# The state's product of a 1,024-step recurrence as four column groups, with a shorter filler product

## The edit

The state's product is issued as four products of 32 output channels each. Product m takes 32 of the 128 columns of `VT` as its weights and writes partitions 32m to 32m + 31 of the bank. All four read the same state, and the last signals `pre2`. The 384-column filler becomes one of 256 columns in both kinds of step.

```diff
-        WARM, WARM_PIECE = (512, 384), (384,)
+        WARM, WARM_PIECE = (512, 256), (256,)
...
                 for w in range(WW):
                     pe.wait_ge(y2, WW * r + w + 1)
-                    mm(bank[w // 16][:, (w % 16) * B:(w % 16 + 1) * B], VT[:, :], YS[:, (w - 1) % WW, :],
-                       start=False, stop=True, skip_group_check=True).then_inc(pre2, 1)
+                    for m in range(4):
+                        last = mm(bank[w // 16][32 * m:32 * m + 32, (w % 16) * B:(w % 16 + 1) * B],
+                                  VT[:, 32 * m:32 * m + 32], YS[:, (w - 1) % WW, :],
+                                  start=False, stop=True, skip_group_check=True)
+                    last.then_inc(pre2, 1)
```

## What the kernel has to compute

```python
def _L1_ffn_ref(x, W, V, gamma, beta):      # x: 32 images x 1024 pixels x 128 channels
    B, T, H = (x.shape[0], x.shape[1], W.shape[0])
    Wx = jnp.einsum('bti,hi->bth', x, W)
    ...                                     # batch norm over all images and pixels
    Vt = V.T
    def step(yt, wx_t):
        yt = jax.nn.sigmoid(wx_t + yt @ Vt)
        return (yt, yt)
    y0 = jnp.zeros((B, H), dtype=Wx.dtype)
    _, ys = jax.lax.scan(step, y0, jnp.swapaxes(Wx, 0, 1))
    return jnp.swapaxes(ys, 0, 1)
```

## Where the time went without the edit

| what | us or share |
|---|---|
| time, median of 3 runs (lowest to highest) | 4070.49 (4065.54 to 4071.11) |
| profiled execution, its time / its span | 4067.71 / 4066.0 |
| PE busy / weight loads busy (PEld) | 3938.3 (97%) / 3194.4 (79%) |
| state's product, L968: matmuls / weight loads, 2,048 of each | 412.3 / 315.1 |
| fillers, L955, matmuls, 1,546 | 459.9 |
| sigmoid, L539, 1,024 | 201.8 |
| L968, L955 and L951 in the chain that ended last | 7%, 7% and 4% of the span |

### Profiler output for the unedited kernel

How to read it: one execution, slowest core, us unless ns; L and a number is a source line. 1 busy time by engine, 2 the same in 40 slices (tenths; PEclk the granted TensorE clock), 3 DMA queues, 4 the chain that set the end, 5 groups by cost and what they waited for, 6 DMA issues and landing times.

```text
span 4066.0 us, 177778 instructions
## 1 busy us (share of the span) xinstructions
PE 3938.3 (97%) x64922; PEld 3194.4 (79%) x64922; DVE 2471.7 (61%) x10709; ACT 1441.1 (35%) x5316; POOL 1364.2 (34%) x3105
## 2 busy tenths in 40 slices
PE   5799999999999999999999999999999969999998
PEld 4578888888888888888888888888888856666665
DVE  7677777777777777777777777777777721111111
ACT  7533333333333333333333333333333312222222
POOL 5324444444444444444444444444444420000000
PEclk8899999999999999999999999999999969999999
DMA  4200000000000000000000000000000001111111
GB/s 155 55 7 11 11 10 11 10 10 11 10 11 10 10 11 10 11 10 10 15 11 11 10 10 11 10 11 10 10 11 10 7 24 41 46 41 46 41 46 52
DMA packets 218878, 87.89 MB, mean 22 GB/s; under 512 B 139953, under 2 KB 205905, under 8 KB 218705
## 3 DMA queue, kind: packets, MB, share of 16 engines
q1 hardware_dynamic: 215168, 83.91, 8.0%
q10 hardware_dynamic: 3664, 3.37, 0.3%
HBM read 53.70 MB, written 33.55 MB: 21 GB/s over the span
## 4 chain that ended last, share of the span: by engine, by line
PE 93%; DVE 3%; issue 2%; POOL 1%; ACT 1%; ACTq 0%; DVEq 0%; POOLq 0%
PE bank L829 25%; PE bank L887 12%; PE bank L817 11%; PE bank L880 8%; PE bank L955 7%; PE bank L968 7%; PE bank L848 7%; PE bank L951 4%; PE bank L859 3%; PE bank L922 3%; PE bank L868 2%; PE bank L907 1%; PE bank L853 1%; DVE STX L560 1%; PE bank L929 1%
## 5 line engine op out<-in xcount | busy, mean ns | idle before, releaser
L829 PE MATMUL bank<-WHH,H 128*32 128x128 f32 x32768 | 1107.7, 276 | 8.7 <-DVE H L622 8.6
L829 PEld LDWEIGHTS bank<-WHH,H 128*32 128x32 f32 x32768 | 832.8, 109 | 216.1 <-issue 93.0
L817 PE MATMUL bank<-WIH,INP 128*32 128x128 f32 x16384 | 635.5, 273 | 1.5 <-DVE INP L657 1.5
L487 ACT ACTIVATE HTOK<-bank 128x128 f32<-128x128 f32 x1024 | 279.3, 273 | 788.6 <-PE bank L829 777.2
L646 DVE SCALAR_TENSOR_TENSOR ACC<-bank,GR,ACC 128x128 f32<-128x128 f32 x1792 | 549.2, 343 | 2.0 <-ACT ACC L494 1.4
L968 PEld LDWEIGHTS bank<-Y,VT 128*128 128x128 f32 x2048 | 315.1, 191 | 249.9 <-ACT Y L539 249.9
L817 PEld LDWEIGHTS bank<-WIH,INP 128*32 128x32 f32 x16384 | 468.8, 110 | 1.8 <-DVE INP L657 1.8
L955 PE MATMUL bank<-INP 128*128 128x384 bf16 (+1 forms) x1546 | 459.9, 354 | 0.5 <-DVE ACC L741 0.5
L745 DVE TENSOR_SCALAR bank<-INP,SH 128x512 f32<-128x512 f32 x66 | 49.7, 754 | 621.8 <-ACT Y L539 620.6
L968 PE MATMUL bank<-Y,VT 128*128 128x32 f32 x2048 | 412.3, 284 | 0.9 <-ACT Y L539 0.9
L539 ACT ACTIVATE Y<-bank 128x32 f32<-128x32 f32 x1024 | 201.8, 197 | 521.0 <-PE bank L968 521.0
(11 more groups left out here) (143 smaller groups left out, 7289.3 us busy)
## 6 DMA issues: line engine op xcount, KB each, us to landing
CI<-in_x SPq DMA_DIRECT2D x64, 256.0 KB, 2.8
XR<-in_x SPq DMA_DIRECT2D x32, 512.0 KB, 5.3
lt_rows<-LC SPq DMA_DIRECT2D x256, 64.0 KB, 1.6
XR<-lt_rows SPq DMA_DIRECT2D x32, 512.0 KB, 3.2
out<-X SPq DMA_DIRECT2D x8, 2048.0 KB, 8.7
WHH<-in_w_hhT ACTq DMA_DIRECT2D x1, 1024.0 KB
X<-in_conv_w ACTq DMA_DIRECT2D x1, 576.0 KB
WIH<-in_w_ihT ACTq DMA_DIRECT2D x1, 512.0 KB
```

The source lines that it names most:

```text
L487: nc.scalar.activation(HTOK[:, :], bPRE[t % 2][:, 0:128], ACT.Tanh).then_inc(tanh_done, 1)
L817: mm(pre[B * j:B * j + B, 0:128].rearrange("p (k i) -> p k i", k=KH), INP[:, par, k, t * B:(t + 1) * B], of_group(WIH[:, k, :], j), start= ...
L829: last = mm(bPRE[t % 2][B * j:B * j + B, 0:128].rearrange("p (k i) -> p k i", k=KH), H[:, ph, k, pt, :], of_group(WHH[:, k, :], j), start= ...
```

## Timing with the edit

The edit cost 8.8% of the run time.

The changed kernel takes 4425.37 us (4424.93 to 4426.01), against 4069.88 us (4065.54 to 4071.11) for the kernel before on the same chip: 1.0876 times as long, with a 95% interval of 1.0857 to 1.0895. In one experiment some executions were over 1.5% slower than its fastest, at a lower mean clock, and its ratio leaves those out.

The account below looks back on a forecast made before the run. The loop of product and sigmoid was taken to bound the last stage at 0.70 us a step; a product of 0.33 instead of 0.41 us saves 0.08 us times 1,024, 82 us, giving 3988 us, range 3945 to 4052.

Parts of the forecast that it names:

- The step that failed: State's product, last stage: loads of different column groups overlap, eight passes at 12 to 25 ns each.
- a chance of 0.08: Whole kernel: chance given to a time slower by over 0.2%; faster by over 0.2% had 0.86.
- the clock as the strongest way there: Last stage: fewer filler columns may lower the granted clock, giving about 4310 us; no chance of its own.
- worth nothing by itself: Last stage's fillers: they run beside the sigmoid, so cutting 128 columns alone should save nothing.
- The forecast saving: State's product, last stage: 0.08 us less in each of 1,024 steps, 82 us in all.
- 0.33 us for the product instead of 0.41: State's product, weight load to modelled end: estimated at 0.30 to 0.39 us, taken as 0.33, against 0.41 before.
- a time of 0.21 us for a single pass: State's product: the last pass, 0.09 to 0.18 us behind the first, needs some 0.21 us from load to end.
- A second step: Last stage's fillers: shorter filler keeps TensorE from becoming the new limit, as 768 columns fit into the sigmoid's time.
- The 4310 us for a fallen clock: Last stage: at mean clock 0.63, 32 steps in 30 us, 0.94 us each, would make the time about 4310 us.
- the pace of the loads: First recurrence: 832.8 us / 32,768 = 25 ns per load, a pace set by 128 moving columns.

## Looking back

### Why the prediction was wrong

**The main cause.** The changed kernel took 4425 us instead of 4070 because TensorE's clock stayed at 1.2 GHz (granted clock 0.50) through nearly the whole last stage, at 1.060 us a step instead of 0.700. Both kernels enter that stage at half clock, behind the pause for the batch norm. The kernel before climbed to full clock within some 20 steps; the changed kernel stayed at half for all but its last nine of 1,024. The column groups made the difference: with the same shorter fillers and the whole 128-column product the clock rose to 1.00 as before, and with the groups and all the filler columns of before it stayed at 0.50.

What keeps it down is that TensorE changes from full array to column groups and back in every step, with little work in between. The kernel before with one tiny product of zeros in a column group added per step stayed at 0.50 and took 4680.86 us. The changed kernel with pieces and fillers in column groups too, so that nothing changes within the stage, entered the stage at 1.00, and where stalls brought it down to 0.50 its steps climbed back each time, fourteen times in all. The changes alone don't keep it down. With three fillers of 512 columns in every step of the first row the clock rose by the end of the third step. In the changed kernel itself it rose behind seven steps that have no piece of the inputs, in which both fillers follow each other between the changes; only the last sixteen steps of the stage are of that kind. And the first recurrence, which alternates column groups and full array as well, stands at nine tenths or more on both pages. How much work it takes isn't worked out here.

**What a change of tiling costs.** In the changed kernel's trace the sigmoid ends at 3700.75 us and the weight load of the grouped product starts at 3701.17, when the full-array fillers are nearly through; in the kernel before, at the same half clock, the load started 0.05 us after the sigmoid, under the running filler. The Trainium skill says in TensorEngine Tiling (Array Packing), section Key Properties, that changing the tiling mode, not just the tile, drains TensorE. The trace agrees: the grouped load waits 0.42 us at half clock. Most of that is the fillers themselves, as in the kernel before the product, though its weights were being loaded, began 0.30 us after the sigmoid. What the drains cost shows in the step: at half clock one of the changed kernel is longer than one of the kernel before (1.060 against 1.04 us) with 128 filler columns less, which are 0.107 us at 1.2 GHz. Whether the emptied array in these drains is what withholds the full clock isn't shown: with the same drains the steps kept it once they had it.

**Step by step.** The step that failed is the one that took the column groups for free beside full-array work: the prediction counted how the groups' loads overlap each other and had no term for the changes between groups and full array. In their place the runs showed drains around every grouped product and a clock that stayed at half, 1.060 us a step.

The prediction gave a slower kernel a chance of 0.08, and named the clock as the strongest way there, but for another reason, the fewer filler columns. Those 128 columns weren't the reason: with all of them put back the changed kernel stayed at half clock and got slower, 4533.29 us. Cutting them was forecast to be worth nothing by itself, and at full clock that held: with the filler cut alone a step took 0.697 us. But of the ten executions of that kernel five took 4136.84 to 4172.58 us, at lower mean clocks, against 4066.69 for the fastest; a later climb to full clock would explain that, and isn't shown.

**The forecast saving.** The prediction estimated 0.33 us for the product instead of 0.41, with a time of 0.21 us for a single pass that its rows don't show. The product became shorter still: with a burst of fillers after the second product, which gave the changed kernel its full clock, it took 0.27 us to its modelled end, and 0.34 us from load to sigmoid instead of 0.45. The step still fell only from 0.700 to 0.680 us (588 sigmoids in 400 us), about 20 us in all instead of 82. A second step failed here, that the shorter filler keeps TensorE from becoming the limit: the grouped load didn't start under the full-array work ahead of it, and began 0.17 us after the sigmoid behind a piece of the inputs and 0.09 us behind two fillers, instead of 0.05. That run took 4064.52 us, 0.9989 times the kernel before (0.9979 to 0.9998), burst included.

**The time on the other side.** The 4310 us for a fallen clock came from a stretch of 30 us with a mean clock of 0.63, read as 32 steps. That stretch mixed both levels, and one of the 32 is ScalarE's table load of 1.28 us and no step. A step wholly at half clock took 1.04 us in the kernel before, by which the same sum gives an estimate of about 4418 us; in the changed kernel it took 1.06 on average.

**What was there to read.** The trace of the kernel before has the drain, in its first recurrence, where products in column groups are followed by one of the full array. Its timeline:

```profile
1500.78 0.46 PEld L817 LDWEIGHTS bank<-WIH,INP 128*32 128x32 f32 x16
1500.89 0.62 PE L817 MATMUL bank<-WIH,INP 128*32 128x128 f32 x16
...
1501.44 0.19 PEld L887 LDWEIGHTS bank<-CCL,CWH 128*128 128x128 f32 x1 [0.20 <-issue]
```

The grouped loads end at 1501.24, and the next full-array load waits for nothing on record until 1501.44, when the grouped products are all but through (modelled end 1501.51). The same 0.20 us stand behind the grouped loads at 2000.98, 2006.62 and 2009.64 us. The prediction took the pace of the loads from this recurrence and left out how a stretch of grouped loads ends.

### What to carry to other kernels

When products in column groups are put between products of the full array, count a drain on each side: in these traces no weight load crossed the change, so the overlap that hides the loads was lost twice. Look up at what clock a stage begins and how it climbs from there. A stage that holds the full clock once it has it may still be unable to reach it from half; then a short dense burst with no gap behind it, more work between the changes at the stage's beginning, or one tiling throughout the stage decides more than the operation that was made shorter. A profile that shows TensorE busy all the time doesn't show that it gets its full clock.

### What the runs showed of the hardware that was not expected

The same steps have two lasting states. The changed kernel's steps stayed at 0.50 through some 1,000 steps when they began there, and at 1.00 through some 1,000 steps when a burst had lifted the clock (4425.37 against 4064.52 us). The Trainium skill says in TensorE: Matmul & The Clock Gate, section What's actually happening, that "the default state is throttled, and activity releases the throttle". The trace agrees for the burst, but here steps with PE busy in 600 of 600 us did not release it.

A gap of little over a microsecond was enough to lose the clock with one kind of step and not with the other. With a burst ahead of the stage and the changed kernel's steps behind it, TensorE was busy 0.11 of the 1.30 us in which ScalarE loaded its table, and the clock fell to 0.50 some 2 us later. With all work of the stage in column groups TensorE stood still for 1.36 us at the same table load, and the clock stayed at 1.00. Each is one trace.

With all work of the stage in column groups a step took 0.58 us against 0.700, but the kernel gained nothing (0.9998), since TensorE stood still for 115 of 600 us, up to 5.6 us at a time, while the queue of instruction loads moved seven times as much as before.
